# The degree, dinv and x scales of the first adjacency product on GpSimd instead of VectorE

### Which function is being tuned?

```python
def _layernorm(x, axis=-1, eps=1e-05): ...           # (x - mean) / sqrt(var + eps)

def adjacent_mat(adj):
    adj = adj + jnp.eye(adj.shape[0], dtype=adj.dtype)
    deg = jnp.sum(adj, axis=1)
    dinv = jnp.where(deg > 0, deg ** (-0.5), 0.0).astype(adj.dtype)
    return dinv[:, None] * adj * dinv[None, :]

def _L0_gnn_ref(x, Coefficient2, A):                 # called with adj for both
    adj = adjacent_mat((A + A.T) * 0.5)
    y = Coefficient2 @ adj
    return y @ x

x = x + _L0_gnn_ref(_layernorm(x), adj, adj)         # x 2048 x 512, adj 2048 x 2048
x = x + _L0_ffn_ref(_layernorm(x)[None], ...)[0]     # shared + 8 routed experts, ternary weights
```

### What does the change do?

All the small instructions on one value per row (or four) that VectorE had in the stream move to GpSimd: degree, guarded degree, `dinv`, and per batch the negated mean, the variance and the two scales; those of step 0's batch of x stay on VectorE. The fused bias scaling becomes two instructions. VectorE's sums of j now wait until the degree of j - 2 has been read.

```diff
+            def x_mean(batch):
+                pool.wait_ge(xab_ok, 2 * UNROLL * batch - UNROLL)
+                nc.gpsimd.tensor_scalar(mv4[:, :, 0], xsum[:, 0, :], -1.0 / D, None, ALU.mult).then_inc(nm_ok, 1)
+
+            def x_scales(batch):
+                pool.wait_ge(xab_ok, 2 * UNROLL * batch)
+                nc.gpsimd.tensor_scalar(r4[:, 0, :], xsum[:, 1, :], 1.0 / D, EPS, ALU.mult, ALU.add).then_inc(xv_ok, 1)
+                x_root(batch)
+                pool.wait_ge(xr_ok, batch + 1)
+                pool.wait_ge(nm_ok, batch + 1)
+                pool.wait_ge(xn_ok, UNROLL * batch)
+                nc.gpsimd.tensor_scalar(r4[:, 2, :], r4[:, 1, :], U_SCALE, None, ALU.mult)
+                nc.gpsimd.tensor_tensor(r4[:, 3, :], mv4[:, :, 0], r4[:, 1, :], ALU.mult).then_inc(xm_ok, 1)
+                pool.wait_ge(xm_ok, batch)
+                nc.gpsimd.tensor_scalar(r4[:, 3, :], r4[:, 3, :], U_SCALE, None, ALU.mult).then_inc(xc_ok, 1)
...
             def degree_root(j, b):
+                deg, safe, root = dv[:, b, 1:2], dv[:, b, 2:3], dv[:, b, 3:4]
+                pool.wait_ge(sum_ok, j + 1)
+                pool.wait_ge(rest_ok, j + 1)
+                nc.gpsimd.tensor_scalar(deg, rs[:, b, 0:1], rs[:, b, 1:2], 0.5, ALU.add, ALU.mult).then_inc(deg_seq, 1)
+                pool.wait_ge(deg_seq, j + 1)
+                nc.gpsimd.tensor_scalar(safe, deg, 1.0, 1e-30, ALU.add, ALU.max).then_inc(deg_ok, 1)
                 pool.wait_ge(deg_ok, j + 1)
-                nc.gpsimd.tensor_tensor(dv[:, b, 3:4], dv[:, b, 2:3], power[:, 0:1], ALU.pow).then_inc(deg_root, 1)
+                nc.gpsimd.tensor_tensor(root, safe, power[:, 0:1], ALU.pow).then_inc(deg_root, 1)
+                pool.wait_ge(deg_root, j + 1)
+                nc.gpsimd.tensor_scalar(dinv[:, j:j + 1], deg, -1.0, root, ALU.is_gt, ALU.mult).then_inc(dinv_ok, 1)
...
                 for s in range(UNROLL):
+                    if s == 3:
+                        x_mean(i + 1)
                     degree_root(UNROLL * i + s + 1, (s + 1) % 2)
                     add_identity(UNROLL * i + s + 1)
-                x_root(i + 1)
+                x_scales(i + 1)
...
                 dve.wait_ge(t_loaded[b], 8 * (j - b) + 16)
+                if not (isinstance(j, int) and j < 2):
+                    dve.wait_ge(deg_seq, j - 1)
...
-                deg, safe = dv[:, b, 1:2], dv[:, b, 2:3]
-                dve.wait_ge(sum_ok, j + 1)
-                dve.wait_ge(rest_ok, j + 1)
-                chained(nc.vector.tensor_scalar(deg, rs[:, b, 0:1], rs[:, b, 1:2], 0.5, ALU.add, ALU.mult), deg_seq, j + 1)
-                nc.vector.tensor_scalar(safe, deg, 1.0, 1e-30, ALU.add, ALU.max).then_inc(deg_ok, 1)
...
                     if more:
                         sums_of(j + 1, (s + 1) % UNROLL)
-                    if not last and s == 2:
-                        x_mean(i + 1)
-                    if not last and s == 3:
-                        x_var(i + 1)
                     if not first:
                         lows(j, s)
-                    if more:
-                        dinv_of(j + 1, (s + 1) % 2)
-                if not last:
-                    x_scales(i + 1, False)
```

More of the change, by code:

```diff
@@ L235, in build @@
         nm_ok = sem("nm_ok")
+        xm_ok = sem("xm_ok")
         xv_ok = sem("xv_ok")
@@ L1057, in x_first, with x_scales @@
                 chained(nc.vector.tensor_scalar(mv4[:, :, 0], mv4[:, :, 0], -1.0, None, ALU.mult), nm_ok, 1)
[L1059 to L1071, removed]
+            def x_scales():
+                dve.wait_ge(xr_ok, 1)
                 nc.vector.tensor_scalar(r4[:, 2, :], r4[:, 1, :], U_SCALE, None, ALU.mult)
@@ L1138, in _ @@
             x_first()
-            dinv_of(0, 0)
-            x_scales(0, True)
+            x_scales()
             stream_round(0, False)
```

### What does the profiler show before the change?

The page is one execution under the profiler, slowest core; times in us unless marked ns, Lnnn a source line. Parts: engine busy times, 40 slices in busy tenths (PEclk is TensorE's granted clock), DMA queues, the critical chain, the costliest instruction groups (busy, mean ns, idle before and its releaser), DMA issues.

```text
span 678.9 us, 15256 instructions
## 1 busy us (share of the span) xinstructions
PE 630.4 (93%) x4993; PEld 364.7 (54%) x4993; DVE 471.1 (69%) x1035; ACT 374.6 (55%) x692; POOL 177.4 (26%) x205
## 2 busy tenths in 40 slices
PE   0799899999988999999988999999999999999995
PEld 0244444444433444444434477776776777767772
DVE  4888987768774555678878399878855655555553
ACT  1667646669886777677756224656543334233331
POOL 2234443222210000003325244000122544353422
PEclk9899999999999999999999999999999999999999
DMA  8999980984868887777678966994396878678651
GB/s 347 418 420 416 419 333 3 226 209 151 243 196 277 261 272 276 261 224 239 214 256 261 198 181 168 237 230 126 73 198 146 182 197 187 187 177 191 167 137 32
DMA packets 107552, 151.67 MB, mean 223 GB/s; under 512 B 64735, under 2 KB 64735, under 8 KB 103393
## 3 DMA queue, kind: packets, MB, share of 16 engines
q1 hardware_dynamic: 91728, 117.74, 57.9%
q0 software_dynamic: 6960, 20.99, 10.6%
q10 hardware_dynamic: 8800, 12.09, 6.2%
HBM read 119.57 MB, written 19.16 MB: 204 GB/s over the span
## 4 chain that ended last, share of the span: by engine, by line
PE 56%; issue 28%; DVE 6%; DMA 6%; POOL 3%; ACT 0%; POOLq 0%; DVEq 0%; SPq 0%; ACTq 0%
PE bank L1626 20%; PE bank L1654 19%; DMA region<-in_adj_t 6%; PE bank L1503 5%; PE bank L1504 5%; PE bank L1505 5%; DVE region L1086 2%; DVE region L1082 1%; POOL rb L692 1%; POOL hb L699 1%; DVE region L1110 1%; DVE work L1106 1%; PE bank L1639 0%; DVE work L1341 0%; DVE work L1351 0%
## 5 line engine op out<-in xcount | busy, mean ns | idle before, releaser
L1654 PE MATMUL bank<-region,work 128*128 (+1 forms) x624 | 141.2, 379 | 1.9 <-DVE work L1351 1.9
L966 ACT ACTIVATE work<-work 128x512 f32<-128x512 f32 x78 | 48.5, 621 | 146.8 <-DVE work L1341 146.8
L1503 PE MATMUL bank<-zreg,work 128*128 (+1 forms) x256 | 97.8, 382 | 9.9 <-DVE work L1272 7.2
L1626 PE MATMUL bank<-zreg,region 128*128 128x128 f16 x1728 | 100.9, 219 | 0.0
L1626 PEld LDWEIGHTS bank<-zreg,region 128*128 (+1 forms) x1728 | 98.2, 98 | 4.5
L1504 PE MATMUL bank<-zreg,work 128*128 (+1 forms) x256 | 97.8, 382 | 0.0
L1505 PE MATMUL bank<-zreg,work 128*128 (+1 forms) x256 | 97.8, 382 | 0.0
L1503 PE MATMUL bank<-region,work 128*128 128x512 f16 x192 | 74.1, 386 | 25.4 <-DVE region L1110 25.3
L1654 PEld LDWEIGHTS bank<-region,work 128*128 128x128 f16 x624 | 58.9, 97 | 67.2 <-issue 4.3
L836 ACT ACTIVATE junk<-work 128x512 f16<-128x512 f32 x116 | 72.8, 627 | 24.8 <-DMA work<-in_w 17.8
L1351 DVE SCALAR_TENSOR_TENSOR work<-work 128x512 f16<-128x512 f32 x78 | 53.5, 692 | 39.4 <-ACT work L973 39.2
(11 more groups left out here) (163 smaller groups left out, 912.3 us busy)
## 6 DMA issues: line engine op xcount, KB each, us to landing
work<-in_w SPq DMA_DIRECT2D x58, 512.0 KB, 4.4
region<-in_adj SPq DMA_DIRECT2D x16, 1024.0 KB, 10.7
region<-in_adj_t SPq DMA_DIRECT2D x16, 1024.0 KB, 7.5
work<-in_adj_t SPq DMA_DIRECT2D x32, 384.0 KB, 4.4
zreg<-s_scratch SPq DMA_DIRECT2D x24, 256.0 KB, 4.3
xb<-in_w SPq DMA_DIRECT2D x10, 512.0 KB, 4.3
zreg<-in_x SPq DMA_DIRECT2D x4, 1024.0 KB, 9.8
h_scratch<-hb POOLq DMA_DIRECT2D x16, 256.0 KB, 4.1
```

The source lines that it names most:

```text
L966: nc.scalar.activation(h1[:, cols], pre[:, cols], ACT.Silu).then_inc(h1_ok, 1)
L1503: nc.tensor.matmul(dst, a_hi, b_hi, start=start, stop=False, skip_group_check=True)
L1626: last = nc.tensor.matmul(ps_h[b][f // 4][:, (f % 4) * P:(f % 4 + 1) * P], w, ht[n % RING][:, c:c + P], start=(f % 4 == 0 and d == 0 and h ...
L1654: last = nc.tensor.matmul(ps_y[b][:, :].rearrange("p (d c) -> p d c", d=DB), h1hl[:, b, h, f * P:(f + 1) * P], w, start=(f == 0 and h == 0 ...
```

### How fast was the old version?

| | |
|---|---|
| median of 3 runs | 679.74 us (679.63 to 680.7) |
| profiled execution, its span | 680.55 us, 678.9 us |
| busy PE / DVE / ACT / POOL | 630.4 / 471.1 / 374.6 / 177.4 us |
| the two sums of a step on VectorE (L1082, L1086) | 1.22 us each, mean |
| the two low parts (L1106, L1110) | 1.22 and 0.76 us, mean |
| degree, safe degree and dinv on VectorE (L1093, L1094, L1099) | 0.214, 0.154 and 0.355 us, mean |
| identity on GpSimd (L652), power of a batch (L636) | 0.632 and 1.020 us, mean |
| ScalarE's two passes over x (L782, L785) | 0.802 and 0.722 us, mean |

### What was expected?

Loads were taken to bound the first product to about 65 us, then TensorE. Gains of 0.45 + 0.81 = 1.26 us at most, part lost in waits, left 0.9 us: 678.8 us forecast, range 677.8 to 680.4.

### Did it help?

Change in run time: +0.81%.

The changed kernel takes 687.28 us (median of 7 runs, 684.98 to 689.96); the kernel before took 681.3 us beside it (7 runs). The ratio is 1.0081, with a 95% interval of 1.0055 to 1.0106: slower by about 5.5 us (0.0081 x 681.3; the two medians lie 6.0 us apart). The profiled execution took 687.0 us, its span is 685.4 us.

The account below looks back on a forecast made before the run.

Parts of the forecast that it names:

- The bound: First product: saturated loads hold the kernel up to about 65 us, then TensorE; only starting blocks 8 and 12 sooner counts.
- the price of GpSimd's small steps: Block 12's chain on GpSimd: about seven small steps at an estimated 0.25 us each, beside the power of 1.33 us.
- the bias of the last batch: End of GpSimd's chain for block 12: from 82.1 us its steps end near 87.4, bringing block 12 to about 90.0.
- The gain of up to 1.26 us: First product: block 8 about 0.45 us sooner, the 0.81 us idle before block 12 gone; 0.9 us expected.
- The strongest other side: GpSimd's steps cost 0.6 us, scales 2.5 us later, block 12 near 92.4, time 680.6 us; slower by over 0.2%: chance 0.14.

### Why was the prediction wrong?

The main cause: GpSimd's small instructions are held up while VectorE runs an addition or subtraction that reads two tensors. VectorE was busy for 24.14 of the 26.20 us from 65.36 us on before the change and for 17.45 after it, most of it with such instructions. The five small instructions of a step, from degree to identity, take 2.02 us beside an idle VectorE and 5.80 us beside a busy one. When VectorE's four large instructions were given one tensor source each (the transpose then not added, the high parts not subtracted), with the loads, the order and GpSimd's instructions as they were, the changed kernel took 1.0024 of the kernel before (0.9998 to 1.0049) instead of 1.0081 (1.0055 to 1.0106), where the unchanged kernel with the same four took 0.9995. The end of the first product then moved by 1.62 us instead of 7.12, and dinv fell from 0.882 to 0.313 us.

- **The bound was read rightly for the end of the product.** The prediction said that the loads hold the kernel until about 65 us and TensorE from there, so that only the gaps in TensorE count. TensorE's idle time in the product rose from 25.4 to 31.4 us, 6.0 us against 5.5 us of longer time. Left out was the clock: after the longest gap it fell, which cost 1.69 us more. And "no instruction that the change moves brings a byte sooner" left out that one can bring it later: between 65 and 92 us the loads fell from 417 to 371 GB/s, as buffers came free late. That this cost time isn't shown: VectorE waited 7.1 us for loads until 112 us, and 10.7 before.
- **The step that failed is the price of GpSimd's small steps.** They were put at an estimated 0.25 us each, from one tensor_scalar that ran near the start, before VectorE had any large work. That is about what they take alone: 0.262, 0.232 and 0.315 us (degree, guarded degree, dinv) with VectorE made to stand still during the chain. In the changed kernel they took 0.465, 0.292 and 0.882 us in the mean, and up to 2.40 us. The trace of before showed the two kinds already, in GpSimd's timeline:

```profile
31.95 0.55 POOL L640 TENSOR_TENSOR dv<-dv,power 128x1 f32<-128x1 f32 x1 [2.98 <-DVE dv L1094]
...
37.07 1.62 POOL L640 TENSOR_TENSOR dv<-dv,power 128x1 f32<-128x1 f32 x1 [3.50 <-DVE dv L1094]
```

The power took 0.55 to 0.59 us in three steps, where it began with no large two-source instruction under way, and 1.45 to 1.62 us in the other thirteen, where a low part had begun (at 37.06 us for the second line). The prediction took the mean of 1.33 us for the power's own price and did not ask what stretched it.
- **Without the contention the bias came when forecast, in part by luck.** The prediction had the bias of the last batch ready near 87.4 us; with one-source instructions on VectorE GpSimd finished it at 87.50 (87.27 + 0.23), with two-source ones at 91.13. But its path began at 83.15 us and not at 82.1, and took 4.35 us and not 5.3, mostly because the power takes 0.57 us there and not 1.33. The prices that the prediction names (seven steps at 0.25, 1.33, 0.63 and 1.02) also add up to 4.73 us, 86.8 and not 87.4; the 0.6 between isn't named.
- **A term was missing: the batch's mean.** It moved one step later in the order and behind the degree chain, and ScalarE's squares and high part stand behind it. ScalarE waited 4.21 us for it once in the changed kernel, and TensorE then 3.43 us before block 11. With one-source instructions ScalarE still waited for it, 7.9 us over the three batches (5.9 in the changed kernel), and TensorE 1.73 us before block 11.
- **The gain of up to 1.26 us never came.** It needed blocks 8 and 12 to start sooner. Even with one-source instructions the change was no faster than its base: block 8 started 0.28 us sooner there (69.88 against 70.16 us), and the wait before block 11 took back more.
- **The strongest other side was the right place and too small.** It named steps of 0.6 us instead of 0.25 and 680.6 us. It counted the batch's end alone; the stretched chain runs in all sixteen steps, and the next step's degree and the batch's scales stand in one queue behind it. With the degree steps alone on GpSimd the kernel lost 0.1% (-0.13% to 0.32%), with the x steps (mean, variance and scales) alone 0.43%, with both 0.81%.
- **The first theory after the result fell too.** The mean's place looked like the culprit, as its wait led straight to the 3.43 us gap. Moved one step earlier it was no longer waited for (0.5 us instead of 5.9), but the wait for the bias rose from 6.9 to 10.8 us and the time stayed (686.89 against 687.28 us). The queue as a whole was late, not one entry. In the one trace of that run the product ended 3.0 us earlier and the rest of the kernel took 2.3 us more, which stays open.

What is left of the cost with one-source instructions, about 2 us against their base, is not clear of noise, and no run divides it. Nor do the times show whether the degree steps and the x steps together cost more than the two apart (0.7 + 2.9 against 5.5 us).

### What carries over to other kernels?

Before moving small steps to GpSimd, look in the trace at one GpSimd instruction that runs both beside VectorE's large instructions and apart from them: the difference is what every moved step pays, and a dependent chain can pay it at each link. The price to use is the one beside the neighbour it will have, not that of a quiet stretch. When one wait of a late in-order queue is taken away and the time stays, another entry of the same queue has taken its place: price the queue, not the entry.

### What was not expected of the hardware?

A GpSimd instruction can be held over more than one VectorE instruction. The dinv at 77.71 us took 1.85 us and ended at 79.56, past the end of two of VectorE's sums (78.32 and 79.47); the longest took 2.40 us, against 0.31 alone. Why that one is hit hardest (it reads its root as a per-row scalar) wasn't tried. VectorE itself hardly paid for it: its 1024-column instructions took 1.218 to 1.225 us in the mean in the changed kernel, as before. The Trainium skill, "SBUF — State Buffer", section "Summary: rules for kernel authors", says that with two SBUF inputs on VectorE and a GpSimd instruction that reads SBUF, the one that issues second blocks fully until the first is finished. The degree at 75.09 us, ended 0.14 us after VectorE's instruction, agrees with that. The dinv held over two instructions goes beyond it, and VectorE was not seen to wait when it came second: in the kernel before, the low part that it began at 32.08 us took 1.21 us as always, beside a power from 31.95 to 32.50 us.

A gap in TensorE can cost more than its length. After the idle 3.43 us before block 11 the granted clock of the changed kernel was 0.54 in the mean from 91.80 to 95.20 us, near the lower of the two levels (1.2 of 2.4 GHz), and back at 0.96 after that. From that block's start to ScalarE's first eviction it took 23.33 us (115.14 - 91.81); from the start of the same block 21.64 us (108.95 - 87.31) in the run with one-source instructions, which kept the full clock: 1.69 us. The kernel before has such a stretch too, 0.53 from 28.75 to 32.20 us after an idle 2.79 us, but there the loads held the kernel. Not every such gap does it: in the run with the batch's mean one step earlier, 3.02 us idle before block 12 left the clock at 1.00 (95.68 to 99.00 us). What parts the two wasn't tried.
